# Two softmax buffers moved to PSUM and two subtractions moved from VectorE to GpSimd in a local-attention kernel

## The edit

The buffer `one` (the softmax's maximum and the reciprocal of its sum) moves into the upper half of the logits' PSUM tile. The pooled tile is scaled in place in PSUM and no longer copied to `sums`. `x_lo` and `y_lo` move from VectorE to GpSimd. On GpSimd, `bias_res` comes after `store_res` instead of before it. Some waits follow: the logits wait for the whole softmax of the step before, and the second half of a load of x waits for a combine.

```diff
-        one = sb("one", [P, 2, NF])
+        one = psl[:, :, NA // 2:NA // 2 + NF]
@@ load_x (sync)
+                    if a == 1:
+                        wait(sp, s_c, lin(t, 4, -16))
@@ gpsimd
+            def x_lo(t):
+                k = ring(t, 2)
+                wait(pool, s_xh, lin(t, 1, 1))
+                nc.gpsimd.tensor_tensor(halves(xl, k), by_parity(k), halves(xh, k).bitcast(F32),
+                                        ALU.subtract).then_inc(s_lo, 1)
+            def y_lo(t):
+                wait(pool, s_yh, lin(t, 1, 1))
+                nc.gpsimd.tensor_tensor(yl[:], y_columns(t), yh[:].bitcast(F32), ALU.subtract).then_inc(s_yl, 1)
@@ gpsimd step
                 if present(t):
                     load_res(t)
+                if present(t + 3):
+                    x_lo(t + 3)
                 if present(t + 4):
                     less_mean(t + 4)
                 if present(t + 5):
                     sum_slab(t + 5)
                 if present(t + 6):
                     load_slab(t + 6)
                 if present(t + -1):
                     wait(pool, s_ra, lin(t, 2))
                 if present(t):
-                    bias_res(t)
+                    y_lo(t)
                 if present(t + -1):
                     store_res(t + -1)
+                if present(t):
+                    bias_res(t)
@@ logits (tensor)
-                wait(pe, s_sm, lin(t, SM, 1 - SM))
+                wait(pe, s_sm, lin(t, SM))
@@ pool_out (scalar)
-                    last = nc.scalar.activation(sums[:, k, a * P:(a + 1) * P], psx[:, a * P:(a + 1) * P], ACT.Identity,
+                    last = nc.scalar.activation(psx[:, a * P:(a + 1) * P], psx[:, a * P:(a + 1) * P], ACT.Identity,
...
-                nc.scalar.activation(ph[:], sums[:, k].rearrange("p (a i) -> p a i", a=2), ACT.Copy).then_inc(s_ph, 1)
+                nc.scalar.activation(ph[:], psx[:, 0:2 * P].rearrange("p (a i) -> p a i", a=2), ACT.Copy).then_inc(s_ph, 1)
@@ pooled_lo (vector)
-                nc.vector.tensor_tensor(pl[:], sums[:, k].rearrange("p (a i) -> p a i", a=2), ph[:].bitcast(F32), ALU.subtract).then_inc(s_pl, 1)
+                nc.vector.tensor_tensor(pl[:], psx[:, 0:2 * P].rearrange("p (a i) -> p a i", a=2), ph[:].bitcast(F32), ALU.subtract).then_inc(s_pl, 1)
@@ vector: x_lo and y_lo are taken out of the functions and of step
```

More of the change, by code:

```diff
@@ L147, in build @@
             "p (a i j c) -> p a i j c", a=2, i=3, j=3)
-        avgm = one[:].rearrange("p q f -> p (q f)")[:, 0:P]
+        avgm = tl[:, 0:P]
         wpt = vtok[:, 2, 5:7].rearrange("p q c -> p (q c)").rearrange("p (a c) -> p a c", a=2)
@@ L254, in y_columns, with halves, by_parity @@
             return y3[:, :, 0:2 + k:1 + k, 1:1 + 2 * P]
+        def halves(a, k):
+            lead = a[:, k]
+            return bass.AP(lead.tensor, lead.offset, [list(lead.ap[0]), list(lead.ap[1]), [ODD, 2], [1, P]])
+        def by_parity(k):
+            return xraw[:, k].rearrange("p a r (l e) -> p (a r) e l", e=2)
         block = ctx.enter_context(nc.Block())
@@ L376, in sum_slab @@
                 nc.gpsimd.tensor_tensor(slab[:, 0], slab[:, 0], slab[:, 1], ALU.add).then_inc(s_pa, 1)
-                wait(pool, s_pl, lin(t, 1, -1))
+                wait(pool, s_um, lin(t, 1, -1))
                 wait(pool, s_pa, lin(t, 2, 1))
@@ L422, in step @@
                 if present(t):
-                    bias_res(t)
+                    y_lo(t)
                 if present(t + -1):
                     store_res(t + -1)
+                if present(t):
+                    bias_res(t)
             run(pool, step)
+            pool.wait_ge(s_yh, NT + 1)
+            nc.gpsimd.tensor_tensor(yl[:, :, 1], y3[:, :, 1, 1:1 + 2 * P], yh[:, :, 1].bitcast(F32),
+                                    ALU.subtract).then_inc(s_yl, 1)
             pool.wait_ge(s_rs[0], res_dmas(NT - 2))
@@ L521, in transpose_slab @@
                 wait(pe, s_pa, lin(t, 2, 2))
-                wait(pe, s_pu, lin(t, 1))
+                wait(pe, s_pl, lin(t, 1))
                 for a in range(2):
@@ L559, in _ @@
             last.then_inc(s_pj, 1)
[L561 to L567, removed]
         @block.scalar
@@ L610, in pool_out @@
             def pool_out(t):
-                k, b = ring(t, 2), image(t)
+                b = image(t)
                 wait(act, s_um, lin(t, 1, 1))
@@ L706, in over_q @@
                 return a.unsqueeze(1).broadcast_to([P, Q, NF])
[L708 to L712, removed]
             def pooled_lo(t):
-                k = ring(t, 2)
                 wait(dve, s_ph, lin(t, 1, 1))
-                nc.vector.tensor_tensor(pl[:], sums[:, k].rearrange("p (a i) -> p a i", a=2), ph[:].bitcast(F32), ALU.subtract).then_inc(s_pl, 1)
+                nc.vector.tensor_tensor(pl[:], psx[:, 0:2 * P].rearrange("p (a i) -> p a i", a=2), ph[:].bitcast(F32), ALU.subtract).then_inc(s_pl, 1)
             def softmax_in(t):
@@ L753, in y_out @@
                 nc.vector.tensor_copy(y3[:, :, 0:3 - k:2 - k, rows], y[:, :, 1:3]).then_inc(s_ye, 1)
-            def y_lo(t):
-                wait(dve, s_yh, lin(t, 1, 1))
-                nc.vector.tensor_tensor(yl[:], y_columns(t), yh[:].bitcast(F32), ALU.subtract).then_inc(s_yl, 1)
             def res_add(t, h):
@@ L775, in step @@
                     y_out(t, 3)
-                if present(t + 3):
-                    x_lo(t + 3)
                 if behind:
                     res_add(t + -1, 1)
-                if here:
-                    y_lo(t)
                 if present(t + 3):
@@ L791, in _ @@
             run(dve, step)
-            dve.wait_ge(s_yh, NT + 1)
-            nc.vector.tensor_tensor(yl[:, :, 1], y3[:, :, 1, 1:1 + 2 * P], yh[:, :, 1].bitcast(F32),
-                                    ALU.subtract).then_inc(s_yl, 1)
             dve.wait_ge(s_rb, NT + 1)
```

## The computation

```python
xn = group_norm(x, 32 groups)
a = mean_2x2(xn) @ attn_w.T + attn_b            # 128x128 windows, 8 heads x 9 x 9 logits
a = softmax(a * scale, axis=-1)
v = unfold(xn, 3, pad=1, stride=2)              # nine 256-vectors for each window
v = einsum('blpi,poi->blpo', v, conv_w)         # nine 256x256 matrices
o = einsum('bnlpq,bnlqd->bnlpd', a, v)
y = fold(o, 3, pad=1, stride=2)                 # overlapping windows are added
out = x + y @ proj_w.T + proj_b
```

## The kernel as it stood

| what | before |
|---|---|
| TensorE busy (matmul) | 4215.8 us, 83% |
| VectorE busy | 4213.6 us, 83% |
| ScalarE busy | 1967.1 us, 39% |
| GpSimd busy | 2259.8 us, 45% |
| granted TensorE clock | 0.981 |
| TensorE matmuls in all | 59924 |
| mean of `yl` (L757), 256 times | 2704 ns |
| mean of `tl` times the reciprocal (L739), 256 times | 2071 ns |
| GpSimd, start of `load_res` in one step | 2605.36 us |
| GpSimd, start of `load_slab` in that step, 0.72 us long | 2611.28 us |
| GpSimd, start of the second sum (L379), 1.21 us long | 2609.43 us |
| GpSimd, start of the store (L409) | 2617.96 us |

### One profiled run, no edit

One profiled execution on the slowest core, in us unless ns is written; L12 is line 12 of the kernel. 1 busy time (PEld: TensorE's weight loads), 2 busy tenths in 40 slices (PEclk: granted clock), 3 DMA queues, 4 the chain that ended last, 5 costly groups with the idle time before them and its releaser, 6 DMA issues.

```text
span 5070.4 us, 154336 instructions
## 1 busy us (share of the span) xinstructions
PE 4215.8 (83%) x59924; PEld 3679.9 (73%) x59924; DVE 4213.6 (83%) x5969; ACT 1967.1 (39%) x3849; POOL 2259.8 (45%) x1809
## 2 busy tenths in 40 slices
PE   0003999998998988989989989999899999999997
PEld 0003887877887877878778777888777888877876
DVE  8987888888887888888888888888887887888886
ACT  0002444444444434444444444444444444444442
POOL 0002454444554544544544544454444445444542
PEclk9999999999999999999999999999999999999999
DMA  9785888888888877888878878888888888888885
GB/s 369 320 340 168 230 240 227 227 223 224 232 238 222 228 212 216 231 223 223 230 218 224 231 219 223 224 239 235 219 225 225 226 241 239 236 227 226 229 225 162
DMA packets 1000863, 1180.73 MB, mean 233 GB/s; under 512 B 416581, under 2 KB 863945, under 8 KB 995785
## 3 DMA queue, kind: packets, MB, share of 16 engines
q1 hardware_dynamic: 715400, 607.59, 41.2%
q0 software_dynamic: 110656, 402.70, 24.4%
q10 hardware_dynamic: 174080, 160.50, 15.1%
HBM read 627.02 MB, written 220.18 MB: 167 GB/s over the span
## 4 chain that ended last, share of the span: by engine, by line
DVE 23%; PE 23%; issue 19%; SPq 14%; ACT 9%; ACTq 8%; DMA 5%; DVEq 1%; POOL 0%
PE psv L455 8%; ACTq L249 8%; PE psp L508 7%; PE psc L498 6%; SPq L249 6%; SPq L311 5%; DVE one L727 5%; DMA agvg<-in_x 4%; ACT yh L624 3%; DVE one L735 3%; DVE tl L729 3%; DVE tl L724 3%; DVE yl L757 2%; SPq L291 2%; PE psl L482 2%
## 5 line engine op out<-in xcount | busy, mean ns | idle before, releaser
L498 PE MATMUL psc<-agvg 126*32 126x78 f32 x40960 | 1124.1, 255 | 256.4 <-DVE y L753 221.1
L498 PEld LDWEIGHTS psc<-agvg 126*32 126x32 f32 x40960 | 997.9, 114 | 416.4 <-DVE y L753 285.0
L455 PE MATMUL psv<-wvh,xl 128*128 128x256 f32 (+1 forms) x3072 | 1098.8, 358 | 121.5 <-ACT vtok L596 75.5
L455 PE MATMUL psv<-wvl,xh 128*128 128x256 f32 (+1 forms) x3072 | 1042.7, 339 | 0.0
L455 PE MATMUL psv<-wvh,xh 128*128 128x256 f32 (+1 forms) x3072 | 1040.4, 339 | 0.0
L398 POOL TENSOR_TENSOR res<-res,pb 128x1024 f32<-128x1024 f32 (+1 forms) x256 | 611.6, 2389 | 650.5 <-DVE res L765 649.8
L757 DVE TENSOR_TENSOR yl<-y,yh 128x1024 fp32r<-128x1024 f32 x256 | 692.3, 2704 | 239.6 <-ACT yh L624 239.6
L624 ACT ACTIVATE yh<-y 128x1024 fp32r<-128x1024 f32 x256 | 273.0, 1067 | 1470.3 <-PE psp L508 1119.9
L391 POOL DMA_DIRECT2D res<-in_x x254 | 183.7, 723 | 1403.4 <-DMA out_y<-res 1340.8
L455 PEld LDWEIGHTS psv<-wvh,xl 128*128 128x128 f32 x3072 | 580.2, 189 | 314.0 <-ACT vtok L602 149.7
L508 PE MATMUL psp<-wph,yl 128*128 128x256 f32 x2052 | 624.8, 304 | 13.6 <-DVE yl L757 9.1
(11 more groups left out here) (81 smaller groups left out, 7359.4 us busy)
## 6 DMA issues: line engine op xcount, KB each, us to landing
agvg<-in_x SPq DMA_DIRECT2D x32, 4096.0 KB, 12.1
slab<-in_x POOLq DMA_DIRECT2D x256, 512.0 KB, 6.9
xraw<-in_x SPq DMA_DIRECT2D x512, 256.0 KB, 5.1
res<-in_x POOLq DMA_DIRECT2D x254, 512.0 KB
out_y<-res POOLq DMA_DIRECT2D x254, 512.0 KB, 5.6
agvg<-vtok ACTq DMA_DIRECT2D x1024, 126.0 KB
agvg<-vtok SPq DMA_DIRECT2D x1024, 126.0 KB
scr_probs<-tl SPq DMA_DIRECT2D x256, 324.0 KB
```

Source lines behind the costliest of these rows:

```text
L455: last = nc.tensor.matmul(psv[:, bank, at * C:(at + n) * C], x_part[:, k, 2 * a + row, first:first + P], w_part[:, a, ki, kj].rearrange("p ...
L498: last = nc.tensor.matmul(psc[part, s % 2, n // 4, 3 * GR * (g - g0):3 * GR * (g - g0 + 1)], vg[0:KP, k, g, n * HD:(n + 1) * HD], probs[:, n],
```

## Measured

The edit saved 3.0% of the run time.

The changed kernel takes 4912.73 us (median of four runs, 4906.1 to 4917.41) against 5062.85 us for the kernel before on the same chip: a ratio of 0.9695, 95% interval 0.9665 to 0.9725, so 150 us or 3% faster. The time lies near the slow end of the forecast range, and the gain is less than half of the forecast 333 us.

A forecast was written before the change was run, and what follows sets the result against it. The prediction took TensorE (17.1 us a step) or GpSimd's loop (6.0 + 4.8 + 5.6 + 0.5 = 16.9 us) as the bound: 17.0 instead of 18.3 us, 1.3 x 256 = 333 us saved, giving 4730 us, range 4610 to 4930.

The forecast's parts named there:

- the forecast range: Predicted time of the changed kernel: 4610 to 4930 us, around 4730 us.
- the forecast 333 us: Whole kernel: 1.3 us saved in each of 256 steps, from 18.3 to 17.0 us a step.
- VectorE stands still while GpSimd computes, and with `one` in PSUM the product falls to about 0.8 us.: VectorE's softmax product: with two SBUF inputs it waits for GpSimd; in PSUM it falls from 3.29 to about 0.8 us.
- VectorE then bounds nothing, and TensorE's wait for the drained combine goes.: VectorE's step: nearly 7 us less work, so it no longer limits, and TensorE stops waiting for the combine's copies.
- GpSimd's two subtractions take about 2.4 us each.: GpSimd's loop: the two 1024-column subtractions it gains take about 2.4 us each, 4.8 us of the sum.
- The case for the slow side: GpSimd's strided subtractions take some 3.5 us each: loop 19.1 us, time about 5270 us; no separate chance given.
- A step takes (5062 - 380)/256 = 18.3 us before.: Kernel before: total time less 380 us for the statistics, over 256 steps, gives 18.3 us a step.
- GpSimd's loop is 16.9 us, rounded to 17.0.: GpSimd's step after the change: 6.0 + 4.8 + 5.6 + 0.5 = 16.9 us, taken as 17.0.
- The 5.6: GpSimd's loop: 5.6 us from the store to the next residual load, with the 2.39 us bias moved into that wait.
- The other terms: GpSimd's loop: 6.0 us from residual load to end of `load_slab`, 4.8 for two subtractions, 0.5 of handing over.
- TensorE and GpSimd both limit near 17 us.: New step: TensorE at 17.1 us from its best stretch, 16.4 of them busy, and GpSimd's loop at 16.9 us.
- the 4.4 us of the two subtractions: VectorE's step: the two subtractions leaving it, 1.21 and 3.16 us, counted within the nearly 7 us taken off.

## Review

### Why the prediction was right in its direction and wrong in its size

**The main cause of the measured gain is that the softmax buffer lies in PSUM.** Before, VectorE's operations with two SBUF inputs stood still while GpSimd computed: the softmax's product with the reciprocal took 2.31 us in the median and up to 4.54, of which 0.83 is its own. With the two PSUM buffers moved alone, and both subtractions left on VectorE, that product took 0.83 us every time and the kernel 4833.72 us, a ratio of 0.9616 to the kernel before (the whole change: 0.9695). With the softmax buffer alone put back into SBUF in the changed kernel, the time was 5545.54 us, and the softmax's subtraction of the maximum took 5.49 us in the median instead of 0.83. The Trainium skill states a rule for this in "SBUF — State Buffer", section "Who interferes with whom": a VectorE instruction with two SBUF inputs contends with a GpSimd instruction that reads SBUF, and one with at most one SBUF input (outside the 2-port modes) doesn't. By that rule the product is free of GpSimd once its second input is in PSUM; the trace agrees, 2306 ns in the median before and 828 after. Two parts are not separated. The pooled tile was not moved alone, but the VectorE operation that reads it took 0.42 us in the median in either place. And with the two buffers moved, TensorE's granted clock rose from 0.981 to 0.994 in the mean, and its busy time for the same 59924 matmuls fell from 4215.8 to 4157.2 us; how much of the gain comes by way of the clock, no run shows.

**Moving both subtractions to GpSimd took part of it back, and that limits the gain to 150 us.** GpSimd, which does its work in a fixed order, became the engine that sets the step. With the low part of x put back on VectorE the changed kernel took 4782.65 us instead of 4912.73; with the low part of y put back instead, 4825.29 us (ratios 0.9463 and 0.9548 against 0.9695). Either alone on GpSimd costs nothing against the PSUM move alone (16.72 and 16.87 us a step against 16.88); together they make it 17.23.

Point by point:

- *VectorE stands still while GpSimd computes, and with `one` in PSUM the product falls to about 0.8 us.* Right: 0.83 us in every step.
- *VectorE then bounds nothing, and TensorE's wait for the drained combine goes.* Right: VectorE's busy share fell from 83 to 61%, and the matmuls of the combine, which waited 202.7 us for VectorE's copies from 800 to 4800 us before, no longer appear among the waits for them. Its weight loads still wait for these copies, 74.2 us where it was 257.9.
- *GpSimd's two subtractions take about 2.4 us each.* Right: 2.44 and 2.39 us. The case for the slow side, 3.5 us each, didn't come.
- *A step takes (5062 - 380)/256 = 18.3 us before.* This is the step that failed, and it cost the most. Only the statistics were taken off, not the filling of the pipeline: the first `yh` starts at 494.7 us, and from the first to the last a step takes (5043.8 - 494.7)/255 = 17.84 us. Every figure that the new step is subtracted from was 0.46 us too high, 0.46 x 256 = 118 us of gain that wasn't there.
- *GpSimd's loop is 16.9 us, rounded to 17.0.* The mechanism was right, the size off: 17.23. The mis-sized term is the time from the store to the next load, about 6.1 us and not 5.6: from 800 to 4800 us the wait for the landing is 657.6 us in 223 cases, 2.95 each, behind 0.75 of issue and 2.41 of bias. The 5.6 was one step; in the kernel before, too, the wait was 1184.2 us in 214 cases over the same stretch, 5.53 each, and 6.3 with the store's 0.73 of issue. The other terms, 11.3 us together, came out near 11.1 (17.23 less 6.1). 0.23 x 256 = 59 us. Both slips together are 177 of the missing 183 us.
- *TensorE and GpSimd both limit near 17 us.* TensorE's side was lower: with the low part of x back on VectorE a step is 16.72 us. So what held the changed kernel was the order of GpSimd's work. The prediction, which added up what left VectorE, didn't ask which of the parts was needed: it counted the 4.4 us of the two subtractions (1.21 and 3.16) as a gain, and left on VectorE they allow a step of 16.88 us.

The rows of waits that these points rest on, of the kernel before and then of the kernel after (us in total, times, longest us; 800 to 4800 us):

```profile
POOL res L391 <- DMA out_y<-res: 1184.2, 214, 7.3
PE psc L498 <- DVE y L753: 202.7, 115, 3.0
```

```profile
POOL res L414 <- DMA out_y<-res: 657.6, 223, 5.0
```

My first theory of the new limit was too simple as well. It was not only the wait for the store: with the load of the residual issued 4.4 us later, so that the landing was covered, the kernel took 4994.19 us (ratio 0.9921), more than the changed kernel. A second ring (from `yl` over `project`, the value products and `xh` to `xl` and GpSimd's sums, 16.48 us in one step) was close behind, and the load's issue had been put into it.

### What to carry to other kernels

Where a VectorE operation on two SBUF tensors changes its length from step to step, look at what GpSimd runs beside it; one operand moved to PSUM freed it here (2306 to 828 ns in the median), and no other engine got busier. Work that goes to GpSimd for the same reason must be paid from GpSimd's own idle time: sum its step in program order with the DMA landings it waits for, and move only as much as fits. Count a step from one instruction's starts in the trace, first to last, and not from the total time less a guessed head; and take a wait from all its steps, not from one.

### What the runs showed of the hardware

- With the softmax buffer put back into SBUF in the changed kernel, a waiting VectorE operation was not let in between two GpSimd computations that only a DMA's issue separated: the subtraction of the maximum, 0.83 us by itself, took 5.62 us, through `yl` (2.39 us), the issue of the store (0.73 us) and the bias (2.41 us). Its median was 5.49 us.
- GpSimd waits too: its 256-column sum, 0.74 us in the median of either kernel, took 1.21 us in a step of the kernel before in which VectorE's product had just got its turn.
- The landing of the same 512 KB store took 5.4 us in the median with the bias behind it in GpSimd's order and 4.3 us with the bias ahead of it.
